# New orders of the four engines' jobs in a graph, LSTM and attention kernel, a finer first graph group, and two jobs on another engine

**Profiler page.** How to read it: one execution, slowest core, us unless ns; L and a number is a source line. 1 busy time by engine, 2 the same in 40 slices (tenths; PEclk the granted TensorE clock), 3 DMA queues, 4 the chain that set the end, 5 groups by cost and what they waited for, 6 DMA issues and landing times.

```text
span 121.6 us, 2264 instructions; the slowest of 8 cores (119.8 to 121.6 us)
## 1 busy us (share of the span) xinstructions
PE 107.8 (89%) x703; PEld 95.5 (79%) x703; DVE 95.6 (79%) x322; ACT 80.6 (66%) x180; POOL 35.3 (29%) x61
## 2 busy tenths in 40 slices
PE   6969999799999999999999999997789999997600
PEld 2569989589888889999999999996777898984300
DVE  0232636999999798897988889899959999999740
ACT  4005389577877958857958857838698789884050
POOL 0002288431000000000000000002995876855770
PEclk9999999999999999999999999999999999999755
DMA  2899993000000000000000000000000000112112
GB/s 76 220 309 243 310 316 134 0 0 0 3 0 0 8 0 0 0 0 5 0 0 0 0 0 5 0 0 0 0 5 3 0 3 0 49 43 76 56 43 89
DMA packets 3612, 6.07 MB, mean 50 GB/s; under 512 B 528, under 2 KB 2064, under 8 KB 3472
## 3 DMA queue, kind: packets, MB, share of 16 engines
q1 hardware_dynamic: 3312, 5.77, 15.6%
q10 hardware_dynamic: 288, 0.15, 0.4%
HBM read 4.87 MB, written 1.05 MB: 49 GB/s over the span
## 4 chain that ended last, share of the span: by engine, by line
PE 53%; DVE 23%; ACT 6%; POOL 6%; DMA 4%; issue 3%; SPq 1%; POOLq 0%
PE bank L708 52%; DMA weight_xT_sb<-weight_x_t 4%; ACT gate L553 4%; DVE stats L388 4%; POOL rstd L474 3%; DVE h1T L696 3%; DVE cell L638 2%; DVE x L663 2%; DVE h1T L675 2%; DVE exp_bias L685 2%; DVE y L700 2%; POOL x L487 2%; DVE moments L391 2%; DVE rstd L396 1%; DVE minus_mean L394 1%
## 5 line engine op out<-in xcount | busy, mean ns | idle before, releaser
L553 ACT ACTIVATE gate<-bank,gate_bias 128x256 f32<-128x256 f32 (+2 forms) x78 | 40.3, 566 | 11.0 <-PE bank L708 10.9
L474 POOL TENSOR_TENSOR rstd<-rstd,neg_half 128x2 f32<-128x2 f32 x16 | 11.2, 700 | 62.4 <-DVE rstd L396 62.3
L708 PE MATMUL bank<-state_hi,wih_hi 128*128 128x256 f32 (+2 forms) x78 | 26.5, 339 | 0.0
L708 PE MATMUL bank<-state_hi,wih_lo 128*128 128x256 f32 (+2 forms) x78 | 25.7, 330 | 0.0
L708 PE MATMUL bank<-state_lo,wih_hi 128*128 128x256 f32 (+2 forms) x78 | 25.7, 329 | 0.0
L708 PEld LDWEIGHTS bank<-state_lo,wih_hi 128*128 128x128 f32 x78 | 14.7, 188 | 1.2
L708 PEld LDWEIGHTS bank<-state_hi,wih_hi 128*128 128x128 f32 x78 | 14.7, 189 | 0.9
L708 PEld LDWEIGHTS bank<-state_hi,wih_lo 128*128 128x128 f32 x78 | 14.7, 189 | 0.9
L708 PE MATMUL bank<-hidden_hi,whh_hi 128*128 128x256 f32 (+2 forms) x48 | 15.3, 320 | 0.0
L708 PE MATMUL bank<-hidden_lo,whh_hi 128*128 128x256 f32 (+2 forms) x48 | 15.1, 314 | 0.0
L708 PE MATMUL bank<-hidden_hi,whh_lo 128*128 128x256 f32 (+2 forms) x48 | 14.9, 311 | 0.0
(11 more groups left out here) (90 smaller groups left out, 228.2 us busy)
## 6 DMA issues: line engine op xcount, KB each, us to landing
x<-wih_t SPq DMA_DIRECT2D x4, 256.0 KB, 7.3
x_sb<-x SPq DMA_DIRECT2D x1, 1024.0 KB, 12.7
...
```

The source lines that it names most:

```text
L474: ins = tt(columns_of, columns_of, neg_half[:, 0:b - a], ALU.pow)
L553: act.activation(gate_tile(n, gate), gate_psum(n, gate), ACT.Tanh, bias=gate_bias[:, w:w + 1], scale=(1.0 if gate == GG else 0.5) * (1.0 i ...
L708: return nc.tensor.matmul(dst, lhsT, rhs, start=start, stop=stop)
```

**Old kernel.**

| what | value |
|---|---|
| median of 3 runs | 124.2 us (123.21 to 125.27) |
| the profiled execution, its time and span | 123.35 us, 121.6 us |
| spans of the cores | 119.8 to 121.6 us |
| PE, DVE busy | 107.8 us (89%), 95.6 us (79%) |
| ACT, POOL busy | 80.6 us (66%), 35.3 us (29%) |
| granted TensorE clock, core 0 | 0.970 |

**Task.**

```python
# x: (128, 128, 128) = batch, node, feature; adj: (128, 128)
h = relu(einsum('ts,bsh->bth', adj, x @ Wg0 + bg0))
h = relu(einsum('ts,bsh->bth', adj, h @ Wg1 + bg1))
for p in range(1, 5):                    # LSTM over windows of p nodes
    nw = 128 // p                        # last state written back at the window's last node
    last = lstm_last(Wih[p-1], Whh[p-1], bih[p-1], bhh[p-1], windows(h, p))
    h = h.at[:, arange(nw) * p + p - 1, :].set(last)
x = layernorm(x + h)
Q, K, V = x @ Wq + bq, x @ Wk + bk, x @ Wv + bv
s = Q @ K.T / sqrt(128) + adj * alpha;  s[adj == 0] = -1e9
refined = softmax(s) @ V @ Wo + bo + x
is_parent = adj.sum(axis=1) > 0
y = refined + gamma * (adj @ refined - refined) * is_parent
out = layernorm(x + y)
```

**Patch.** The first four batches go through the graph layers as two groups of two instead of one of four; the parts in which x is loaded stay the same. All four lists and the bank list are new. The attention constants (mix, fold, mt, mask) move back in the lists of PE and DVE. The rests `wlo:4` and `wlo:6` (hidden weights of window lengths 3 and 4) and the bias addition `xb:0` go from POOL to DVE. The diff's core (the rest of the orders, the bank list and the renamed semaphores left out):

```diff
-GRAPH = [(0, 4), (4, 8), (8, 12), (12, 16)]
+GRAPH = [(0, 2), (2, 4), (4, 8), (8, 12), (12, 16)]
...
-FIRST_BATCHES = GRAPH[0][1] // 2
-X_PARTS = [(0, FIRST_BATCHES), (FIRST_BATCHES, GRAPH[0][1]), *GRAPH[1:]]
+X_PARTS = GRAPH
...
 PE_ORDER = """
-XW:0 XW:1 AGG1:0 AGG1:1 HW:0 XW:2 HW:1 AGG2:0 XW:3 AGG2:1 AGG1:2 IHi:0 IHi:1 IHg:0 IHg:1 HW:2 IHo:1 AGG1:3 AGG2:2
-IHo:0 MT:0 HW:3 IHo:2 IHi:2 AGG2:3 IHg:2 FOLD:0 IHi:4 IHg:4 IHo:4 IHi:5 IHg:3 IHi:3 IHg:5 IHo:3 IHf:5 IHo:5 HHi:5
...
+XW:0 XW:1 AGG1:0 AGG1:1 XW:2 HW:0 HW:1 AGG1:2 AGG2:0 AGG2:1 XW:3 XW:4 HW:2 AGG1:3 IHi:0 AGG2:2 HW:3 IHg:0 IHo:0 AGG1:4
+IHi:1 IHg:1 AGG2:3 IHo:1 HW:4 IHo:2 IHg:2 IHi:2 AGG2:4 IHg:4 IHi:4 IHo:4 IHo:5 IHi:3 IHo:3 IHg:3 FOLD:0 IHg:5 IHf:5
+IHi:5 HHi:5 HHf:5 HHg:5 HHo:5 IHi:6 IHg:6 IHo:6 IHg:7 IHi:7 IHf:7 IHo:7 MT:0 IHg:8 IHi:8 IHo:8 IHf:9 HHg:7 HHi:7 HHf:7
...
 DVE_ORDER = """
-gb:0 z1:0 z1:1 z2:0 z1:2 z2:1 l2:0 z1:3 l2:1 C:0 z2:2 C:1 mix:0 H:1 HI:1 l2:2 LO:1 z2:3 HI:0 H:0 mt:0 LO:0 mask:0
-fold:0 C:2 l2:3 C:4 H:2 HI:2 HI:4 H:4 C:3 LO:4 LO:2 HI:3 H:3 LO:3 TF:5 TI:5 C:5 HI:5 H:5 C:6 LO:5 H:6 HI:6 LO:6 C:8
-H:8 HI:8 LO:8 TF:7 TI:7 C:7 TF:9 H:7 HI:7 TI:9 LO:7 C:9 HI:9 H:9 C:11 LO:9 HI:11 H:11 LO:11 TF:10 TI:10 C:10 TF:12
...
-st2:0 sc:6 iv:3 mx:6 rf:3 sc:5 ag2:0 mx:5 ep2:0 y2:3 st2:3 sc:7 ag2:3 mx:7 ep2:3 y2:2 iv:6 st2:2 rf:6 iv:5 ag2:2 rf:5
-ep2:2 sc:4 y2:6 mx:4 iv:7 st2:6 rf:7 ag2:6 y2:5 ep2:6 st2:5 y2:7 iv:4 ag2:5 rf:4 ep2:5 st2:7 ag2:7 y2:4 ep2:7 st2:4
-ag2:4 ep2:4
...
+z1:0 z1:1 gb:0 z1:2 z2:0 z2:1 l2:0 l2:1 z1:3 z1:4 z2:2 wlo:4 l2:2 z2:3 C:0 wlo:6 H:0 HI:0 C:1 l2:3 LO:0 z2:4 H:1 HI:1
+LO:1 C:2 l2:4 HI:2 H:2 C:4 LO:2 mix:0 H:4 HI:4 C:3 LO:4 fold:0 HI:3 H:3 LO:3 TF:5 TI:5 C:5 C:6 HI:5 H:5 H:6 LO:5 HI:6
+mt:0 LO:6 C:8 mask:0 H:8 HI:8 LO:8 TI:7 TF:7 C:7 TF:9 HI:7 H:7 TI:9 LO:7 C:9 HI:9 H:9 LO:9 C:11 HI:11 H:11 LO:11 TI:10
+TF:10 C:10 TF:12 H:10 HI:10 TI:12 LO:10 C:12 HI:12 H:12 C:14 LO:12 HI:14 H:14 LO:14 TI:13 TF:13 TF:15 C:13 TI:15 C:15
...
+mx:3 ep1:4 st1:7 sc:2 ag1:7 mx:2 ep1:7 iv:1 y1:5 rf:1 st1:5 xb:0 ag1:5 iv:3 ep1:5 rf:3 sc:0 y2:1 mx:0 st2:1 iv:2 ag2:1
+rf:2 y2:3 ep2:1 st2:3 sc:6 ag2:3 mx:6 ep2:3 y2:2 iv:0 st2:2 rf:0 ag2:2 ep2:2 sc:7 y2:0 mx:7 st2:0 iv:6 ag2:0 rf:6
+ep2:0 sc:5 mx:5 y2:6 sc:4 iv:7 mx:4 st2:6 rf:7 ag2:6 iv:5 ep2:6 rf:5 y2:7 st2:7 iv:4 ag2:7 y2:5 rf:4 ep2:7 st2:5 ag2:5
...
 ACT_ORDER = """
-g1:0 g1:1 whi:0 h2:0 whi:1 h2:1 whi:2 g1:2 whi:3 Gi:0 whi:5 Gg:0 Gi:1 Gg:1 whi:6 Go:1 TC:1 g1:3 TC:0 h2:2 Go:0 whi:4
...
+g1:0 g1:1 g1:2 h2:0 h2:1 whi:0 whi:1 whi:2 whi:3 g1:3 whi:4 Gi:0 whi:5 h2:2 whi:6 Gg:0 Go:0 g1:4 TC:0 Gi:1 Gg:1 h2:3
+Go:1 TC:1 Go:2 Gg:2 Gi:2 h2:4 TC:2 Gg:4 Gi:4 Go:4 TC:4 Gi:3 Go:3 Gg:3 TC:3 Gi:5 Gf:5 Gg:5 Go:5 Gi:6 Gg:6 TC:5 Go:6
...
 POOL_ORDER = """
-wlo:0 wlo:1 wlo:2 wlo:3 wlo:5 wlo:6 one:0 wlo:4 rs1:1 xb:1 rs1:3 rs1:0 nm1:0 rs1:2 xb:0 nm1:2 xb:3 xb:2 rs1:5 rs1:6
-nm1:6 xb:5 xb:6 rs1:7 rs2:1 xb:7 rs1:4 nm1:4 xb:4 rs2:0 nm2:0 rs2:3 rs2:2 nm2:2 rs2:6 nm2:6 rs2:5 rs2:7 rs2:4 nm2:4
+wlo:0 wlo:1 wlo:2 wlo:3 wlo:5 one:0 rs1:1 rs1:3 xb:1 xb:3 rs1:2 rs1:0 nm1:2 nm1:0 xb:2 rs1:6 nm1:6 rs1:4 xb:6 rs1:7
+xb:4 rs1:5 xb:7 xb:5 rs2:1 rs2:3 rs2:2 nm2:2 rs2:0 nm2:0 rs2:6 nm2:6 rs2:7 rs2:5 rs2:4 nm2:4
 """
...
-SHARED = {"nm1": ("DVE", "POOL", "ACT"), "nm2": ("DVE", "POOL", "ACT"), "LO": ("DVE", "POOL")}
+SHARED = {"nm1": ("DVE", "POOL", "ACT"), "nm2": ("DVE", "POOL", "ACT"), "LO": ("DVE", "POOL"), "wlo": ("DVE", "POOL"),
+          "xb": ("DVE", "POOL")}
...
+                if stage == "wlo":
+                    loaded, raw, parts, a, b = WEIGHTS[n]
+                    dve.wait_ge(loaded, 16)
+                    dve.wait_ge(done["whi"], nth("whi", n))
+                    return tt(parts[1][:, a:b], raw[:, a:b], f32(parts[0][:, a:b]), ALU.subtract)
+                if stage == "xb":
+                    group = ATTEND[n]
+                    dve.wait_ge(done[by("nm1", n)], nth(by("nm1", n), n))
+                    if opens_on("xb_DVE", n):
+                        dve.wait_ge(done["fold"], nth("fold", 0))
+                    return tt(by_batch(cols(biased, group)), by_batch(cols(x1, group)), spread(shift_rows[:], group),
+                              ALU.add)
...
```

More of the change, by code:

```diff
@@ new lines @@
+IHi:1 IHg:1 AGG2:3 IHo:1 HW:4 IHo:2 IHg:2 IHi:2 AGG2:4 IHg:4 IHi:4 IHo:4 IHo:5 IHi:3 IHo:3 IHg:3 FOLD:0 IHg:5 IHf:5
+IHi:5 HHi:5 HHf:5 HHg:5 HHo:5 IHi:6 IHg:6 IHo:6 IHg:7 IHi:7 IHf:7 IHo:7 MT:0 IHg:8 IHi:8 IHo:8 IHf:9 HHg:7 HHi:7 HHf:7
+HHo:7 HHf:9 IHi:9 IHg:9 HHi:9 HHg:9 IHo:9 IHf:10 HHo:9 IHi:10 IHo:10 IHg:10 IHi:11 IHg:11 IHo:11 IHf:12 IHi:12 HHi:10
+HHg:10 HHf:10 HHo:10 IHg:12 HHf:12 HHg:12 HHi:12 IHo:12 IHi:13 HHo:12 IHg:13 IHf:13 IHi:14 IHg:14 IHo:14 IHg:15 IHf:15
+IHi:15 IHo:13 HHi:13 HHg:13 HHf:13 HHf:15 HHi:15 HHg:15 HHo:13 IHo:15 HHo:15 IHi:16 IHg:16 IHf:16 IHo:16 IHi:17 IHo:17
@@ new lines @@
+IHi:18 IHg:18 HHg:16 HHi:16 HHf:16 IHo:18 IHi:19 IHo:19 HHo:16 IHg:19 IHg:17 IHf:17 IHf:19 HHg:19 HHf:19 HHi:19 HHg:17
+HHi:17 HHf:17 HHo:17 HHo:19 IHg:20 IHo:20 IHi:20 IHf:20 IHf:21 LNT:1 LNT:3 IHi:21 HHg:20 HHf:20 HHi:20 HHo:20 IHg:21
+LNT:0 LNT:2 IHo:21 XT:1 HHf:21 HHg:21 HHi:21 KQ:1 XT:3 VAL:1 HHo:21 VAL:3 SCORE:1 KQ:3 XT:2 LNT:6 LNT:7 LNT:4 SCORE:3
+KQ:2 AT:1 XT:0 VAL:2 SCORE:2 KQ:0 AV:1 VAL:0 AT:3 LNT:5 SCORE:0 XT:6 AV:3 AT:2 KQ:6 VAL:6 XT:4 OUT:1 SCORE:6 AV:2
+OUT:3 XT:7 VAL:4 AT:0 OUT:2 XT:5 KQ:7 AV:0 KQ:5 VAL:7 AT:6 SCORE:7 OUT:0 AV:6 VAL:5 SCORE:5 KQ:4 AT:7 OUT:6 SCORE:4
@@ L73 @@
+AV:7 AT:5 AV:5 AT:4 OUT:7 AV:4 OUT:5 OUT:4
 """
 DVE_ORDER = """
-gb:0 z1:0 z1:1 z2:0 z1:2 z2:1 l2:0 z1:3 l2:1 C:0 z2:2 C:1 mix:0 H:1 HI:1 l2:2 LO:1 z2:3 HI:0 H:0 mt:0 LO:0 mask:0
-fold:0 C:2 l2:3 C:4 H:2 HI:2 HI:4 H:4 C:3 LO:4 LO:2 HI:3 H:3 LO:3 TF:5 TI:5 C:5 HI:5 H:5 C:6 LO:5 H:6 HI:6 LO:6 C:8
-H:8 HI:8 LO:8 TF:7 TI:7 C:7 TF:9 H:7 HI:7 TI:9 LO:7 C:9 HI:9 H:9 C:11 LO:9 HI:11 H:11 LO:11 TF:10 TI:10 C:10 TF:12
-H:10 TI:12 HI:10 C:12 LO:10 HI:12 H:12 LO:12 C:14 H:14 HI:14 LO:14 TF:13 TI:13 C:13 TF:15 TI:15 C:15 H:15 HI:15 LO:15
@@ new lines @@
+H:13 HI:13 HI:15 LO:13 H:15 LO:15 C:18 TI:16 TF:16 C:16 H:18 HI:18 LO:18 HI:16 H:16 LO:16 TF:19 TI:19 C:19 TI:17 TF:17
+C:17 HI:19 H:17 H:19 LO:19 y1:1 y1:3 st1:1 st1:3 ag1:1 ag1:3 TF:20 TI:20 ep1:1 C:20 y1:2 ep1:3 st1:2 HI:20 ag1:2 H:20
+ep1:2 LO:20 y1:0 st1:0 ag1:0 ep1:0 TF:21 TI:21 C:21 H:21 sc:1 mx:1 y1:6 y1:4 st1:6 st1:4 ag1:6 y1:7 ep1:6 sc:3 ag1:4
+mx:3 ep1:4 st1:7 sc:2 ag1:7 mx:2 ep1:7 iv:1 y1:5 rf:1 st1:5 xb:0 ag1:5 iv:3 ep1:5 rf:3 sc:0 y2:1 mx:0 st2:1 iv:2 ag2:1
+rf:2 y2:3 ep2:1 st2:3 sc:6 ag2:3 mx:6 ep2:3 y2:2 iv:0 st2:2 rf:0 ag2:2 ep2:2 sc:7 y2:0 mx:7 st2:0 iv:6 ag2:0 rf:6
@@ L86 @@
+ep2:0 sc:5 mx:5 y2:6 sc:4 iv:7 mx:4 st2:6 rf:7 ag2:6 iv:5 ep2:6 rf:5 y2:7 st2:7 iv:4 ag2:7 y2:5 rf:4 ep2:7 st2:5 ag2:5
+y2:4 ep2:5 st2:4 ag2:4 ep2:4
 """
 ACT_ORDER = """
-g1:0 g1:1 whi:0 h2:0 whi:1 h2:1 whi:2 g1:2 whi:3 Gi:0 whi:5 Gg:0 Gi:1 Gg:1 whi:6 Go:1 TC:1 g1:3 TC:0 h2:2 Go:0 whi:4
-Go:2 Gi:2 h2:3 Gg:2 Gi:4 Gg:4 TC:2 Go:4 TC:4 Gg:3 Gi:3 Go:3 TC:3 Gi:5 Gf:5 Gg:5 Go:5 Go:6 TC:5 Gi:6 Gg:6 TC:6 Gg:8
-Gi:8 Go:8 TC:8 Gf:7 Gi:7 Gg:7 Go:7 Gf:9 TC:7 Gg:9 Gi:9 Go:9 TC:9 Gg:11 Gi:11 Go:11 TC:11 Gg:10 Gf:10 Gi:10 Go:10 Gf:12
@@ new lines @@
+Go:1 TC:1 Go:2 Gg:2 Gi:2 h2:4 TC:2 Gg:4 Gi:4 Go:4 TC:4 Gi:3 Go:3 Gg:3 TC:3 Gi:5 Gf:5 Gg:5 Go:5 Gi:6 Gg:6 TC:5 Go:6
+TC:6 Gg:8 Gi:8 Go:8 TC:8 Gg:7 Gi:7 Gf:7 Go:7 Gf:9 TC:7 Gi:9 Gg:9 Go:9 TC:9 Gi:11 Gg:11 Go:11 TC:11 Gi:10 Gg:10 Gf:10
+Go:10 Gf:12 TC:10 Gg:12 Gi:12 Go:12 TC:12 Gi:14 Gg:14 Go:14 TC:14 Gi:13 Gg:13 Gf:13 Gf:15 Gi:15 Gg:15 Go:13 TC:13
+Go:15 TC:15 Gi:18 Gg:18 Gg:16 Gi:16 Gf:16 TC:18 Go:18 TC:16 Go:16 Gg:19 Gf:19 Gi:19 Gg:17 Gi:17 Gf:17 TC:19 Go:17
+Go:19 TC:17 Gg:20 Gf:20 Gi:20 Go:20 TC:20 nm1:1 nm1:3 xt:1 Gf:21 Gg:21 Gi:21 kq:1 xt:3 va:1 TC:21 Go:21 va:3 kq:3 xt:2
@@ L96 @@
+ex:1 kq:2 at:1 xt:0 va:2 ex:3 kq:0 va:0 at:3 ex:2 xt:6 nm1:4 at:2 kq:6 va:6 xt:4 nm1:7 ex:0 nm1:5 xt:7 at:0 va:4 xt:5
+kq:7 ex:6 kq:5 va:7 at:6 nm2:3 nm2:1 ex:7 va:5 kq:4 at:7 ex:5 at:5 ex:4 at:4 nm2:7 nm2:5
 """
 POOL_ORDER = """
-wlo:0 wlo:1 wlo:2 wlo:3 wlo:5 wlo:6 one:0 wlo:4 rs1:1 xb:1 rs1:3 rs1:0 nm1:0 rs1:2 xb:0 nm1:2 xb:3 xb:2 rs1:5 rs1:6
-nm1:6 xb:5 xb:6 rs1:7 rs2:1 xb:7 rs1:4 nm1:4 xb:4 rs2:0 nm2:0 rs2:3 rs2:2 nm2:2 rs2:6 nm2:6 rs2:5 rs2:7 rs2:4 nm2:4
+wlo:0 wlo:1 wlo:2 wlo:3 wlo:5 one:0 rs1:1 rs1:3 xb:1 xb:3 rs1:2 rs1:0 nm1:2 nm1:0 xb:2 rs1:6 nm1:6 rs1:4 xb:6 rs1:7
@@ L142 @@
         BANK_USES.append((name, n))
-BANKS = [0, 1, 2, 3, 4, 5, 6, 7, 0, 1, 2, 3, 4, 5, 6, 7, 0, 1, 2, 3, 5, 4, 6, 7, 0, 1, 3, 2, 4, 6, 7, 5, 1, 3, 2, 4,
[4 rows of a table removed]
+BANKS = [0, 1, 2, 3, 4, 5, 6, 7, 0, 1, 2, 3, 4, 5, 6, 7, 0, 1, 2, 3, 4, 5, 6, 7, 1, 0, 2, 3, 4, 5, 6, 7, 1, 0, 2, 3,
[4 rows of a table added]
 N_BANKS = 8
@@ L277, in opens @@
             return TURNS[stage][0] == n
+        opens_on = opens
         def last_of(n, *stages):
@@ L448, in _ @@
                     pool.wait_ge(done["whi"], nth("whi", n))
-                    tt(parts[1][:, a:b], raw[:, a:b], f32(parts[0][:, a:b]), ALU.subtract).then_inc(done[stage], 1)
```

(11 more changed lines are left out.)

**Outcome.** Change in run time: -0.95%.

| what | before | after |
|---|---|---|
| median of all runs (21 each) | 124.67 us (123.21 to 125.78) | 122.75 us (122.29 to 124.11) |
| the profiled execution, its time and span | 123.35 us, 121.6 us | 122.69 us, 120.9 us |
| spans of the cores | 119.8 to 121.6 us | 119.0 to 120.9 us |
| PE, DVE busy | 107.8 us, 95.6 us | 109.5 us, 96.5 us |
| ACT, POOL busy | 80.6 us, 35.3 us | 81.8 us, 31.3 us |

Executions in which the cores of a die ran longer at a lower granted clock, or that took over 1.5% more than the fastest of their kernel, were left out of every ratio, so a ratio can differ from that of the medians. The ratio after/before is 0.9905, 95% interval 0.9876 to 0.9933. The executions of before that count have a median of about 124.0 us, so the gain is 124.0 x 0.0095 = 1.2 us, about half of the 2.3 us that were forecast. 121.9 us was 0.9 us too low.

What follows compares the result with a forecast made beforehand. TensorE was taken to bound the kernel up to about 84 us, and VectorE behind 92 us. The sum was 124.2 - 1.0 - 0.8 - 0.5 = 121.9 us, with a range of 120.4 to 123.8 us.

Steps and rivals of the forecast that it cites:

- That a gain before 26 us is kept: TensorE before 26 us: whatever it gains there stays, since it is busy all 50.00 us from 26 to 76 us.
- Term 1: TensorE's 1.24 us wait at 7.07 us for x's third part: two small aggregations fit in, gaining 1.0 us.
- Term 2: TensorE's 0.79 us wait at 24.49 us for the mixing matrix goes when constants are requested later, gaining 0.8 us.
- such collisions before 26 us cost nothing that TensorE sees: Before 26 us, VectorE operations slowed beside GpSimd work (0.83 against 0.41 us) were claimed to cost TensorE nothing.
- Term 3: VectorE in the tail: new order saves half of 1.2 us of GpSimd collisions, after 0.35 us addition cost; put at 0.5 us.
- TensorE's idle between 84 and 92 us stays in large part: TensorE's 2.0 idle us between 84 and 92 us hang on normalised inputs and were to remain mostly.
- The other side: Small instructions and weight rests load VectorE before 26 us, LSTM states come late, the tail's order fits worse: 125.3 us.

**Why the prediction was right in direction and wrong in size.**

The kernel became 1.2 us faster (ratio 0.9905) because TensorE, which sets the pace up to 78 us, loses less in the first 26 us: at 78 us it is 1.5 us ahead. With the new orders of the first part (up to LSTM step 19) alone, and the old ones behind, the ratio was 0.985 (0.979 to 0.991), at least the whole gain. It is half of the 2.3 us that were forecast. The wait for x gave 0.5 instead of 1.0 us, and the last part (behind LSTM step 19, here the tail), which was to save 0.5 us, gave time back in the traces. TensorE's wait for the first normalised group doubled from 0.91 to 1.83 us, and behind it some cores lost the 2.4 GHz level and with it 1.5 us each, in 17 of 19 executions at least one of the eight.

**That a gain before 26 us is kept: right up to 78 us, wrong behind it.** TensorE has no idle time from 26 to 76 us in either kernel, and the last product of LSTM step 19 starts 1.5 us earlier (78.16 to 76.68 us). The step assumed the same for what follows. But there TensorE waits for states and normalised groups from VectorE and ScalarE, and these do not come earlier by the same amount. With the old orders behind it, 1.0 us of a lead of 1.7 us reached the last product. With the new ones it was 1.0 of 1.5 us on cores that kept their clock, and nothing on the others, which ended 0.5 us late.

**Term 1, 1.0 us from the wait for the third part of x: the mechanism held, the size was half.** Two small aggregations fill the wait. But the 1.24 us were read on the slowest core of the kernel before. Four of the others waited 0.19 to 0.78 us at that place, and three showed no wait there but a slower product ahead of it. The two aggregations also have pauses of their own (on core 4 they spread from 6.27 to 7.6 us). After the same work (first product and aggregation of eight batches, second product of four) TensorE stood at 10.08 us instead of 10.57 us (medians of the cores): 0.5 us.

**Term 2, 0.8 us from asking later for the constants: wrong as it was reasoned, its number near by luck.** The prediction read the wait of 0.79 us for the mixing matrix as a gain that comes by moving the request. Moved by itself (with the mask behind it) it made the kernel slower, ratio 1.011 (1.003 to 1.019): TensorE waited 0.6 us for the next producer, the first layer's output from ScalarE, and 0.4 us more at a state's rest that now stood behind the moved work on VectorE. The output was late because two cell updates on VectorE took 1.73 and 1.35 us beside GpSimd's weight rests. With the rests on VectorE as well they took 0.69 and 0.68 us, and TensorE was 0.85 us earlier. So one step that failed is the sentence that such collisions before 26 us cost nothing that TensorE sees: they were hidden behind the mixing wait, and had to go together with it. The whole change does both (its first such update takes 0.7 us on six of eight cores, 0.9 and 1.6 us on two). By subtraction, 1.0 us of the 1.5 us at step 19 is this wait with what it covered; no run measures that share by itself.

**Term 3, 0.5 us in the tail: absent, and the main step that failed.** Collisions on VectorE behind 78 us cost 1.3 us before and 1.1 us after (excess of each operation over the median of its form, where it is above 0.1 us, on cores that kept their clock), while the bias addition that moved there costs 0.3 to 0.4 us: the balance is -0.1 us or less. The prediction saw the tail as a sum of VectorE durations. What counted was the order around the first layer norm. Handling two groups together lengthened the first group's chain from 1.85 to 2.40 us (addition to negated mean), so TensorE, ready 1.3 us earlier, waited 1.83 us for it instead of 0.91 us. Behind the wait the new order wins 0.6 us back (28.4 instead of 29.0 us up to the last product) on a core that keeps its clock. In all, from LSTM step 19 to the last product such a core took 36.2 us, where the old tail took 35.7 us behind the old first part and 36.4 us behind the new one. With the new tail put on the old first part the trace gave the same 36.2 us. The sentence that TensorE's idle between 84 and 92 us stays in large part missed that one wait in it could grow.

**The clock: put at nothing, without a reason.** Behind the longer wait TensorE's granted clock falls to the 1.2 GHz level on some cores (matmuls of 256 columns start every 0.21 us instead of 0.12 us). The profiled execution shows the price for a core: 29.9 instead of 28.4 us from the first normalised group to the last product, 1.5 us. With the wait filled by eight matmuls of zeros the clock stayed at 1.00 on all eight cores and all took 28.5 us, and with the old order of the tail it stayed at 1.00 too. What it takes from the time of the slowest core is an estimate. 36 of 152 core runs had a mean clock of at most 0.972 and were 1.5 us longer than the others. Without those cores the slowest of each execution would be 120.3 us in the median, with them it is 121.0 us: 0.7 us, and at most that, since the slowest of fewer cores is earlier in any case. The price in the time was not measured: with the wait filled the ratio was 0.9876 (0.9802 to 0.9950), which holds both 0.9905 and a gain of 0.7 us, and the slowest core was at 120.75 us in the median, only 0.25 us better.

**The other side, 125.3 us by late LSTM states and a tail order that fits worse.** Both happened in small: the first state that TensorE needs behind step 19 was ready only just in time, and the tail order cost 0.5 us, or 2.0 us on a core that lost its clock, rather than the 3 us that it took to lose.

Still open: the end of the kernel behind the last product also became 0.5 us shorter (7.1 to 6.6 us in the median of the cores), which nobody forecast and which is part of the measured gain. In the traces the last store lands 1.9 us after its issue instead of 2.4 us. The same shortening stands in the kernel with the first part's new orders alone (6.65 us) and in the one with the last part's alone (6.6 us), and it is missing where only the mixing matrix moved (7.15 us); no run explains it.
